# Two attention stages of a four-layer tower rewritten as paired flows, and the projections of four attentions issued in pairs

## The chip, the cores and the metric

The kernel runs on one core of a Trainium2 chip (TensorE, VectorE, ScalarE, GpSimd and the DMA queue of SyncE; PE, DVE, ACT, POOL and SP in the profile). The metric is the device time of one execution in microseconds.

## The reference

64 sequences of 256 token ids go through an embedding and four layers, each an attention and a feed-forward part on 64 channels, all in float32. Every part is `h = h + part(layernorm(h))`. The four attentions that the change touches, cut to their shapes:

```python
# second_attention: 8 heads of 64 channels, strictly causal, row 0 gives zeros
q, k, v = x @ Wq + bq, x @ Wk + bk, x @ Wv + bv          # 64 -> 512 each
att = softmax(where(j >= i, -inf, q k^T / 8));  att[row 0] = 0
out = (att v) @ Wu + bu                                  # 512 -> 64
# expert_attention: 4 heads of 16 channels, 4 query sets, causal, no 1/sum mask
sx = x @ hl_w.T + hl_b;  q = sx wq[n, e];  k = sx wk[n];  v = sx wv[n]
# third_attention: 8 heads of 32 channels, odd-causal mask
# second_routed_attention: rmsnorm, 4 query heads and 2 key heads of 16, rotary, causal
q = q * cos + rotate_half(q) * sin;  k = k * cos + rotate_half(k) * sin
```

## The kernel before

The rows of `h` are worked in 32 groups of 512 rows (GT = 4 tiles of 128; two sequences of 256). The stages run one after the other: embedding, first_attention, first_mixture, second_attention, expert_heads (expert_attention, then a feed-forward), third_attention, third_layer_block (second_routed_attention, then second_mixture), last_attention, third_mixture, store. Each stage is a block with one program for each engine; semaphores (class `Count`) tie them.

For a group, `Front` makes statistics (DVE, with the power -0.5 on POOL), normalised rows `xn` (DVE), four transposes on PE and a move by ACT into `K.xU`, channels by rows. With `dup` the 64 channels stand twice, on partitions 0 to 63 and 64 to 127; without it the upper half is zeros or unused. Projections are "jobs": a matmul from `K.xU` into a PSUM bank, and a move out of it by ACT or DVE with the bias.

There are three orders of work around this.

- `attention_stage` (L939, used by second_attention L1669): for a group twelve units of 512 score columns, one after the other. A unit is scores, masks (bf16), maximum (DVE L546), exponentials (ACT L572), four transposes (PE L521), a move (ACT L581), values (PE L530, 65 columns, of which the last is the sum), reciprocal and product on DVE. The contraction is over 128 partitions, of which 64 are zeros in `kT`. Behind the units come twelve projections of 512 columns (L1685, L1689, L1694), and then the tail: 16 transposes (L1155), four moves (L1168), 16 products (L1161).
- `piped_stage` (L698, used by second_routed_attention L1721): the same units, eight of 384 score columns, with the projections of the next group placed between them.
- `Flow` (L1238, used by expert_attention L1890 and third_attention L2201): a step takes a pair of units, one from partitions 0 to 63 and one from 64 to 127, in two banks. `pe_scores` (L1310) issues the scores of both in turn and then the masks (L1323). The exponentials of a scaled flow also give the sums (L1379), POOL divides the probabilities (L1408), and `lag` steps later they are transposed (L1332) and moved, one of the pair by ACT and one by DVE (L1396). Values are then multiplied with the weights `vt` as the stationary operand, in column groups of the array (L2250: four of 32), so that the result comes out transposed and needs no transposes in its tail (L2268). A table `place` puts each job at a (step, slot): slots 0, 1 and 2 lie ahead of, between and behind the two transposes of a step; negative steps are those of the group before. On every engine the jobs of a slot are handled at that slot, in order: each projection alternates between banks 6 and 7 and waits until the job that had its bank has been moved.

A step of `Flow.tensor` before:

```python
self.pe_scores(pe, g, u, s)
for slot in range(3):
    for job in self.at.get((s, slot), ()):
        self.tensor_job(pe, job, g, u)
    if slot < 2: ... self.pe_turn(pe, gg, uu, t, slot)
```

## Time and profile before

| | |
|---|---|
| median of 3 runs | 9929.32 us (9876.79, 9929.32, 16667.43) |
| profiled execution | 9886.03 us, span 9883.9 us, granted TensorE clock 0.901 |
| PE busy | 8321.5 us (84%) |
| DVE / ACT / POOL busy | 5753.9 (58%) / 4391.2 (44%) / 2016.9 us |
| second_attention | about 1795 to 3340 us |
| expert_attention | about 3356 to 4952 us |
| third_attention | about 5537 to 6447 us |
| second_routed_attention | about 6460 to 7465 us |

The span is the profiled execution's work on the core; its time is 2.1 us longer. The page gives busy shares of the whole; what a stage is worth is read from its own stretch. In a timeline a row's first number is its start, the second its length to the end of its last instruction, which runs on while the next begins (matmuls overlap), so the cost of a matmul group is taken from start to start. A row of busy time by stretch gives the stretch and its length, the busy time of PE, PE's weight loads, DVE, ACT and POOL with the number of records, then the granted TensorE clock (1 is 2.4 GHz), the DMA share and GB/s. A float32 matmul leaves two records, a float32 transpose and a bf16 matmul one each.

### The profile page before, as it was taken

To read this page: it belongs to the slowest core of one execution; us is meant where nothing else is said; L and a number is where in the kernel's file an instruction comes from. 1 tells how busy PE (TensorE), PEld (TensorE's weight loads), DVE (VectorE), ACT (ScalarE), POOL (GpSimd) and SP (SyncE) were. 2 spreads that over 40 slices of the span, in tenths; PEclk is the share of its full clock that TensorE was granted. 3 is DMA by queue.
4 is the path that set the end of the run, shared out by engine and by line. 5 is a ranking of instruction groups with operands and counts; after the bars stand their busy time and mean duration, and the time that the engine had idled before them with its cause. 6 is when DMAs were issued, how large, how long until landed. Compare 5 with 4: busy or idle time off the path is not lost. (4 is left out here: it accounts for less than half of the span.)

```text
span 9883.9 us, 185729 instructions
## 1 busy us (share of the span) xinstructions
PE 8321.5 (84%) x56883; PEld 6112.2 (62%) x56883; DVE 5753.9 (58%) x16173; ACT 4391.2 (44%) x10755; POOL 2016.9 (20%) x2233
## 2 busy tenths in 40 slices
PE   2777999899999899999932699978888888778998
PEld 0555777777777666666622466656665655445776
DVE  1555777554455566766644566655556676554554
ACT  0222444455555566766711488833333333223443
POOL 5112555100000000000023355410002222101222
PEclk9667999999999999999966799988888999667999
DMA  1000000000000000000000000000000000000000
GB/s 27 0 0 0 0 0 0 0 0 0 0 0 0 12 1 2 1 2 1 1 0 0 1 0 0 0 0 0 0 0 0 0 0 0 0 0 0 0 0 17
DMA packets 22402, 16.85 MB, mean 2 GB/s; under 512 B 20784, under 2 KB 20912, under 8 KB 21680
## 3 DMA queue, kind: packets, MB, share of 16 engines
q1 hardware_dynamic: 18096, 13.49, 0.4%
q8 instruction: 167, 2.74, 0.1%
q0 software_dynamic: 4096, 0.27, 0.1%
q14 instruction: 43, 0.35, 0.0%
HBM read 9.55 MB, written 4.19 MB: 1 GB/s over the span
## 5 line engine op out<-in xcount | busy, mean ns | idle before, releaser
L2430 PEld LDWEIGHTS bank<-weights,f_hidden 128*128 128x128 f32 x10240 | 1250.7, 194 | 297.3 <-DVE f_weighted L2651 147.1
L2430 PE MATMUL bank<-weights,f_hidden 128*128 128x64 f32 x10240 | 1321.9, 277 | 0.0
L221 POOL TENSOR_SCALAR rwork<-mv 128x4 f32<-128x4 f32 x370 | 84.3, 228 | 5049.1 <-DVE mv L197 4940.6
L2406 PE MATMUL bank<-f_xT,weights 64*128 64x512 f32 x3624 | 1007.3, 648 | 108.6 <-DVE f_hidden L2660 58.3
L2488 ACT ACTIVATE f_hidden<-bank,weights 128x512 f32<-128x512 f32 x1032 | 652.5, 683 | 973.1 <-PE bank L2406 973.1
L572 ACT ACTIVATE probs<-bank,negmax 128x128 f32<-128x128 f32 (+1 forms) x1546 | 548.7, 418 | 1137.0 <-DVE negmax L546 698.1
L1349 DVE TENSOR_REDUCE negmax<-bank 128x2 f32<-128x512 f32 (+2 forms) x1280 | 754.9, 631 | 415.7 <-PE bank L1323 410.2
L530 PE MATMUL bank<-values,probsT 128*128 128x65 f32 (+1 forms) x5132 | 737.3, 288 | 69.8 <-ACT probsT L581 68.6
L530 PEld LDWEIGHTS bank<-values,probsT 128*128 128x128 f32 x5132 | 704.6, 212 | 133.6 <-ACT probsT L581 114.6
L2528 POOL TENSOR_TENSOR f_sum<-f_sum,f_weighted 128x512 f32<-128x512 f32 x416 | 526.8, 1266 | 1252.5 <-DVE f_weighted L2651 1248.0
L546 DVE TENSOR_REDUCE negmax<-bank 128x4 f32<-128x512 f32 (+2 forms) x906 | 424.5, 495 | 477.2 <-PE bank L513 433.0
L1381 ACT ACTIVATE probs<-bank,negmax 128x128 f32<-128x128 f32 (+1 forms) x2048 | 688.1, 453 | 15.7 <-DVE negmax L1349 15.5
L1332 PE MATMUL bank<-weights,probs 128*128 128x128 f32 x4608 | 634.3, 275 | 21.0 <-issue 18.3
L1332 PEld LDWEIGHTS bank<-weights,probs 128*128 128x128 f32 x4608 | 535.5, 143 | 187.1 <-issue 156.9
L511 PE MATMUL bank<-a_kT,a_qT 128*128 128x256 f32 (+1 forms) x2304 | 542.1, 375 | 97.4 <-DVE values L1653 95.9
L1396 ACT ACTIVATE probsT<-bank 128x512 f32<-128x512 f32 (+1 forms) x640 | 364.9, 570 | 317.2 <-PE bank L1332 314.9
L1408 POOL TENSOR_TENSOR probs<-probs,rden 128x256 f32<-128x256 f32 (+1 forms) x512 | 412.3, 827 | 435.3 <-DVE rden L1358 435.3
L2651 DVE TENSOR_TENSOR f_weighted<-bank,f_weights 128x512 f32<-128x512 f32 x512 | 353.0, 689 | 235.1 <-PE bank L2430 196.8
L1320 PE MATMUL bank<-f_kT,f_qT 64*128 64x128 f32 (+1 forms) x4096 | 445.6, 348 | 45.0 <-issue 41.8
L511 PEld LDWEIGHTS bank<-a_kT,a_qT 128*128 128x128 f32 x2304 | 389.9, 211 | 134.7 <-DVE values L1653 100.2
L2406 PEld LDWEIGHTS bank<-f_xT,weights 64*128 64x128 f32 x3624 | 293.9, 190 | 289.9 <-DVE f_hidden L2660 116.2
L1396 DVE COPY probsT<-bank 128x512 f32<-128x512 f32 (+1 forms) x640 | 402.6, 629 | 113.8 <-PE bank L1332 108.3
(331 smaller groups left out, 15634.3 us busy)
## 6 DMA issues: line engine op xcount, KB each, us to landing
out<-h SPq DMA_DIRECT2D x8, 512.0 KB, 6.7
turn_rows<-in_turns,ids POOLq DMA_INDIRECT x128, 2.4
weights<-in_image SPq DMA_DIRECT2D x1, 1296.0 KB, 8.0
weights<-in_image SPq DMA_DIRECT2D x1, 1284.5 KB, 15.1
weights<-in_image SPq DMA_DIRECT2D x1, 1240.0 KB, 8.9
weights<-in_image SPq DMA_DIRECT2D x1, 1189.0 KB, 11.5
masks_in<-in_masks SPq DMA_DIRECT2D x1, 960.0 KB, 4.9
weights<-in_image SPq DMA_DIRECT2D x1, 816.5 KB, 5.3
```

Of the source, the lines that this page charges most:

```text
L511: ins = pe.matmul(b[:, c:c + w], lhsT, rhs, start=n == 0 or not unit.masks, stop=not unit.masks, skip_group_check=True)
L530: ins = pe.matmul(K.bank[OB[t % 2]][:, n * unit.vw:(n + 1) * unit.vw], self.pT[:, t % 2, blk * P:(blk + 1) * P], val, start=m == 0, stop=m ...
L572: ins = a.activation(self.p[:, s % self.RP, c + m * w:c + (m + 1) * w], src[:, c + m * w:c + (m + 1) * w], ACT.Exp, bias=self.nm[:, s % 4, ...
L1320: ins = pe.matmul(b[:, c:c + w], lhsT, rhs, start=n == 0, stop=False, skip_group_check=True)
L1332: ins = pe.transpose(K.bank[TURN_BANKS[k]][:, c:c + P], self.p[:, self.slot(u, t, self.RP), k, c:c + P], K.W("ident"))
L1349: ins = v.tensor_reduce(self.nm[:, t % 4, k, r:r + n], b[:, c:c + n * w].rearrange("p (a b) -> p a b", a=n), AX.X, ALU.max, negate=True)
L1381: ins = a.activation(self.p[:, s, k, x], b[:, x], ACT.Exp, bias=self.nm[:, t % 4, k, r:r + 1])
L1396: ins = eng.activation(self.pT[:, s, k, 0:n], src, ACT.Copy) if who == "act" else eng.tensor_copy(self.pT[:, s, k, 0:n], src)
L2406: return pe.matmul(out[:, :], w[r, (c // 2) * P:(c // 2 + 1) * P], xs[u][r, :], start=True, stop=True)
L2430: ins = pe.matmul(bank[:, at:at + C], hT[:, c % R, j * P:(j + 1) * P], self.w2[:, w * C:(w + 1) * C], start=(opens and j == 0 and e == 0) ...
L2488: a.activation(hT[:, c % R, :], z[:, :], ACT.Relu, bias=self.b1[:, c:c + 1]).then_inc(hr.sem, 1)
L2528: p.tensor_tensor(acc[:, u, :, :, :].rearrange("p a b c -> p (a b c)"), (acc[:, u, :, :, :] if m else first[:, :, :, :]).rearrange("p a b ...
```

## The change

second_attention and second_routed_attention become flows (six and four steps a group, with values in two column groups of 64 and in four of 32). `Front` writes the channels twice in all four attentions, the weights of a pair of projections lie on the two halves of the partitions, and the two jobs of a pair follow each other in a new slot -1. On PE that slot lies between the scores and the masks of a step; on DVE it lies ahead of the maxima, on ACT ahead of the first move. In third_attention the jobs are reordered from q k v, q k v to q q, k k, v v; in second_routed_attention the plain and the turned weights are the two halves. The diff, cut to its core:

```diff
@@ class Flow @@
-        for b in banks:
+
+    def pe_masks(self, pe, u, t):
+        K, pair = self.K, self.pair(u, t)
+        for b in [K.bank[b] for b in SCORE_BANKS[t % 2]]:
             for c, w, m in pair.masks:
...
@@ Flow.tensor @@
-                for slot in range(3):
+                for slot in range(-1, 3):
                     for job in self.at.get((s, slot), ()):
                         self.tensor_job(pe, job, g, u)
-                    if slot < 2:
+                    if slot == -1 and self.runs(g):
+                        self.pe_masks(pe, u, s)
+                    if 0 <= slot < 2:
@@ Flow.vector @@
                 normalise(g, s, -1)
+                for job in self.at.get((s, -1), ()):
+                    self.move_job(v, "vec", job, g, u)
@@ second_attention @@
-    front = Front(K, "ln", (1e-5,))
+    front = Front(K, "ln", (1e-5,), dup=True)
...
+        def qjob(u, c):
+            return ("vec", lambda pe, b, g: pe.matmul(b[:, :], K.W("a1_q")[half(c), c // 2 * P:(c // 2 + 1) * P], K.xU[half(c), :], start=True, stop=True),
...
+        def pvjob(u, s, mp):
...
+                for a in range(2):
+                    m = 2 * mp + a
+                    for t, blk, kb, at in ((3 * s, m, 0, 0), (3 * s + 1 + mp, 2 * a, 0, P), (3 * s + 1 + mp, 2 * a + 1, 1, P)):
+                        for p in range(2):
+                            ins = pe.matmul(b[C * p:C * p + C, a * SEQ + at:a * SEQ + at + P], vt[u][:, 2 * s + kb, 2 * m + p, :],
+                                            f.pT[:, f.slot(u, t, f.RT), p, blk * P:(blk + 1) * P],
...
+        place = {("val", 0): (0, -1), ("val", 1): (0, -1), ("val", 2): (1, -1), ("val", 3): (1, -1), ("front", 0): (-5, 2),
+                 ("proj", 0): (-4, -1), ("proj", 1): (-4, -1), ("proj", 2): (-3, -1), ("proj", 3): (-3, -1), ("proj", 4): (-2, -1),
+                 ("proj", 5): (-2, -1), ("proj", 6): (-1, -1), ("proj", 7): (-1, -1),
+                 ("pv", 0): (4, 1), ("pv", 1): (5, 1), ("pv", 2): (7, 1), ("pv", 3): (8, 1), ("tail", 0): (9, 1)}
...
-    attention_stage(K, "a1", 2, front, make)
+    flow_stage(K, 2, front, make)
@@ second_routed_attention @@
+            return ("vec", lambda pe, b, g: pe.matmul(b[:, :], K.W(w)[0:C, :], K.xU[0:C, :], start=True, stop=True),
...
+            return ("vec", lambda pe, b, g: pe.matmul(b[:, :], K.W(w)[C:P, :], K.xU[C:P, :], start=True, stop=True), mv)
...
+        place = {("pv", 0): (4, 2), ("front", 0): (-3, 2), ("proj", 0): (-2, -1), ("proj", 1): (-2, -1), ("pv", 1): (6, 1),
+                 ("proj", 2): (-1, -1), ("proj", 3): (-1, -1), ("proj", 4): (-1, 1), ("tail", 0): (7, 2)}
...
-    piped_stage(K, 5, front, 5, make)
+    flow_stage(K, 5, front, make)
@@ expert_attention @@
-                 ("front", 0): (-9, 0), ("proj", 0): (-8, 0), ("proj", 1): (-7, 0), ("proj", 2): (-6, 0), ("proj", 3): (-5, 0),
-                 ("proj", 4): (-5, 2), ("proj", 5): (-4, 0), ("proj", 6): (-3, 0), ("proj", 7): (-2, 0)}
+                 ("front", 0): (-9, 0), ("proj", 0): (-7, -1), ("proj", 1): (-7, -1), ("proj", 2): (-5, -1), ("proj", 3): (-5, -1),
+                 ("proj", 4): (-4, -1), ("proj", 5): (-4, -1), ("proj", 6): (-3, -1), ("proj", 7): (-3, -1)}
@@ third_attention @@
-                "proj": [[f(u, c) for c in range(2) for f in (qjob, kjob, vjob)] for u in range(2)],
+                "proj": [[f(u, c) for f in (qjob, kjob, vjob) for c in range(2)] for u in range(2)],
...
-        place = {("front", 0): (-5, 0), ("proj", 0): (-5, 2), ("proj", 1): (-4, 0), ("proj", 2): (-4, 2), ("proj", 3): (-3, 0),
-                 ("proj", 4): (-3, 2), ("proj", 5): (-2, 0), ("pv", 0): (7, 2), ("pv", 1): (11, 1), ("tail", 0): (12, 1)}
+        place = {("front", 0): (-5, 0), ("proj", 0): (-4, -1), ("proj", 1): (-4, -1), ("proj", 2): (-3, -1), ("proj", 3): (-3, -1),
+                 ("proj", 4): (-2, -1), ("proj", 5): (-2, -1), ("pv", 0): (7, 2), ("pv", 1): (11, 1), ("tail", 0): (12, 1)}
```

**PE, second_attention.** Before, the middle of a group: one unit's scores, masks and transposes, and the values of the unit before (128x65).

```order
L511 MATMUL bank1<-a1_kT,a1_qT 128x256 x2
L513 MATMUL bank1<-masks 128x128 x2
L518 REGISTER_ALU
L521 MATMUL bank3<-weights,probs_2910 128x128 x4
L530 MATMUL bank6<-values_2891,probsT_2911 128x65 x4
L511 MATMUL bank2<-a1_kT,a1_qT 128x256 x2
L513 MATMUL bank2<-masks 128x128 x2
```

After, a step of the flow with two value projections (L1706) and a values job of twelve 64x128 matmuls (L1721).

```order
L1320 MATMUL bank2<-a1_kT1,a1_qT1 128x256
L1320 MATMUL bank3<-a1_kT1,a1_qT1 128x256
L1320 MATMUL bank2<-a1_kT1,a1_qT1 128x256
L1320 MATMUL bank3<-a1_kT1,a1_qT1 128x256
L1706 MATMUL bank6<-weights,xT_upper 128x512
L1706 MATMUL bank7<-weights,xT_upper 128x512
L1326 MATMUL bank2<-masks 128x128 x2
L1326 MATMUL bank3<-masks 128x128 x2
L1335 MATMUL bank4<-weights,probs_2891 128x128 x4
L1721 MATMUL bank6<-probsT_2892,a1_values0 64x128 x12
L1335 MATMUL bank5<-weights,probs_2891 128x128 x4
```

The units are now in pairs, the projections stand between scores and masks, and each values job covers four score blocks of both halves.

**PE, third_attention.** Before, from the first key projection (L2227, into bank 7) to the value projection (L2235) behind it; between them the masks, two transposes and the tail's product.

```order
L2227 MATMUL bank7<-xT_upper,weights 128x512
L1329 REGISTER_ALU
L1330 REGISTER_ALU
L1332 MATMUL bank4<-weights,probs_8434 128x128 x2
L1421 ISA
L2268 MATMUL bank6<-weights,a2_outT 128x64 x8
L1329 REGISTER_ALU
L1332 MATMUL bank5<-weights,probs_8434 128x128 x2
L1421 ISA
L2235 MATMUL bank7<-weights,xT_upper 128x256 x2
```

After, both key projections (L2320) in one step, and both value projections (L2328) in the next, into the same two banks.

```order
L2320 MATMUL bank7<-xT_upper,weights 128x512
L1424 REGISTER_ALU
L2320 MATMUL bank6<-xT_upper,weights 128x512
L1326 MATMUL bank2<-masks 128x256
L1326 MATMUL bank3<-masks 128x256
...
L1424 ISA
L2328 MATMUL bank7<-weights,xT_upper 128x256 x2
L1424 REGISTER_ALU
L2328 MATMUL bank6<-weights,xT_upper 128x256 x2
```

The second value projection now stands behind the move of the second key projection, which is one of two in a row on ACT.

## Rows read from the trace of the kernel before

**Rows 1.** The page: busy time of PE over the span.

```profile
PE 8321.5 (84%) x56883; PEld 6112.2 (62%) x56883; DVE 5753.9 (58%) x16173; ACT 4391.2 (44%) x10755; POOL 2016.9 (20%) x2233
```

**Rows 2.** Busy time by stretch: first attention, the four stages, last attention.

```profile
270.00:910.00 640.00, 488.29 (x1879) 344.85 (x1879) 382.71 (x1632) 147.96 (x286) 119.62 (x190) 0.67 0.00 0
1795.00:3340.00 1545.00, 1484.77 (x9752) 1203.68 (x9752) 767.55 (x2260) 809.40 (x1833) 41.73 (x66) 0.98 0.00 0
3356.00:4952.00 1596.00, 1500.36 (x13216) 1053.92 (x13215) 1102.34 (x2211) 1097.84 (x2896) 39.19 (x62) 0.98 0.01 1
5537.00:6447.00 910.00, 850.12 (x8316) 600.56 (x8316) 598.08 (x1588) 748.45 (x2656) 449.53 (x574) 0.99 0.00 0
6460.00:7465.00 1005.00, 824.83 (x4935) 658.92 (x4935) 566.07 (x1995) 328.10 (x879) 83.91 (x134) 0.87 0.00 0
8440.00:9060.00 620.00, 447.68 (x1573) 301.15 (x1574) 300.47 (x991) 162.49 (x293) 58.21 (x89) 0.63 0.00 0
```

**Rows 3.** Timeline of PE, second_attention: start us, us, line, op.

```profile
2310.11 1.05 PE L530 MATMUL bank<-values,probsT 128*128 128x65 f32 x8
2311.00 1.08 PE L511 MATMUL bank<-a_kT,a_qT 128*128 128x256 f32 x4
2311.92 0.27 PE L513 MATMUL bank<-masks 128*128 128x128 bf16 x2
2312.03 0.61 PE L521 MATMUL bank<-weights,probs 128*128 128x128 f32 x4
2312.47 1.00 PE L530 MATMUL bank<-values,probsT 128*128 128x65 f32 x8
...
2327.10 1.02 PE L1694 MATMUL bank<-weights,xT_upper 128*128 128x512 f32 x2
2327.96 1.91 PE L1155 MATMUL bank<-weights,a_o_sb 128*128 128x128 f32 x16
2330.91 3.76 PE L1161 MATMUL bank<-weights,outT 128*128 128x64 f32 x32 [1.04 <-ACT outT L1168]
2334.50 1.11 PE L511 MATMUL bank<-a_kT,a_qT 128*128 128x128 f32 x8
```

**Rows 4.** Timeline of PE, third_attention.

```profile
5902.76 1.10 PE L2235 MATMUL bank<-weights,xT_upper 128*128 128x256 f32 x4 [0.76 <-ACT a_kT L2228]
...
5907.36 1.13 PE L1320 MATMUL bank<-a_kT,a_qT 64*128 64x256 f32 x8
5908.43 0.60 PE L1323 MATMUL bank<-masks 128*128 128x512 bf16 x2
...
5912.74 1.52 PE L2250 MATMUL bank<-probsT,a_values 128*32 128x128 f32 x48
5914.18 0.71 PE L1320 MATMUL bank<-a_kT,a_qT 64*128 64x128 f32 x8
5914.83 0.39 PE L1323 MATMUL bank<-masks 128*128 128x256 bf16 x2
```

**Rows 5.** Timeline of the other engines, third_attention.

```profile
5908.03 2.74 ACT L2228 ACTIVATE a_kT<-bank,weights 32x512 f32<-32x512 f32 x4
5908.94 1.29 DVE L1349 TENSOR_REDUCE negmax<-bank 128x2 f32<-128x512 f32 x2 [1.64 <-PE bank L1323]
...
5911.41 0.47 ACT L1379 ACTIVATE probs<-bank,negmax 128x256 f32<-128x256 f32 x1
...
5911.88 0.47 ACT L1379 ACTIVATE probs<-bank,negmax 128x256 f32<-128x256 f32 x1
```

**Rows 6.** Timeline of DVE, second_routed_attention: rotary part of the keys, maxima of a unit.

```profile
6920.18 0.69 DVE L1754 TENSOR_TENSOR r_t<-bank,weights 128x512 f32<-128x512 f32 x1 [0.20 <-PE bank L1759]
...
6920.90 2.78 DVE L1757 TENSOR_TENSOR r_kT<-r_t 32x512 f32<-32x512 f32 x4
...
6926.30 0.61 DVE L546 TENSOR_REDUCE negmax<-bank 128x1 f32<-128x128 f32 x2
```

**Rows 7.** Timeline of PE, expert_attention: the turn of the loop.

```profile
4114.23 1.16 PE L1320 MATMUL bank<-f_kT,f_qT 64*128 64x128 f32 x16 [2.98 <-issue]
```

263 lines of the change are left out of this document (160 added, 103 removed).

## The prediction

> **What bounds the kernel now.** I read the page first: PE is busy for 84% of the span, DVE for 58%, ACT for 44% [rows 1]. That is an average, so the second view is the busy time by stretch [rows 2]. Second, expert and third attention keep PE busy for 96, 94 and 93% of their stretches at a granted clock of 0.98 and 0.99 (nearly always the 2.4 GHz level); second routed attention for 82% at 0.87. ACT reaches 82% in third attention (748 of 910), DVE 69% in expert attention. So in three of the four stages PE's own work is the time, and an edit is worth what it takes off PE until ACT or the order between engines ends last. With 32 groups and some 15 us ahead of the first scores, a group takes 49.4 us in expert attention, 27.9 in third, 31.0 in second routed; second attention has 33 rounds of projections, so 1545 / 33 = 46.8. Third came the timeline of PE, start to start [rows 3, 4], because a busy matmul row runs into the next one.
>
> **Second attention, PE's sum before.** [rows 3]: two score matmuls of 256 columns 0.92, two masks 0.11, four transposes 0.44 (0.11 each), four value matmuls 0.89, a 512-column projection 0.86 (2327.10 to 2327.96), 16 tail transposes 16 x 0.11 = 1.8, 16 products 2334.50 - 2330.91 = 3.6 (0.22 each, although only 64 columns wide). A group: 12 projections 10.3, scores 12 x 0.93 = 11.2, masks 1.7, transposes 12 x 0.44 = 5.3, values 12 x 0.89 = 10.7, tail 1.8 + 3.6, front 0.4: 45.0. With the 1.04 that PE waits for outT and some 0.7 of small waits that is the 46.8.
>
> **Second attention after.** Six steps. In third attention two pairs of 256-column scores take 5908.43 - 5907.36 = 1.07, and two pairs of 128 columns 5914.83 - 5914.18 = 0.65 [rows 4]. Run one after the other, four 256-column matmuls would take 4 x 0.43 = 1.71, so the halves do run side by side, and 1.07 - 0.86 = 0.21 is lost once per visit. An early step here has four pairs of 128 columns, 4 x 0.22 + 0.21 = 1.07 too. Scores: 6 x 1.07 = 6.4. Masks 1.7, transposes 5.3, front 0.4, product 3.6 stay. Values: four jobs of twelve 64x128 matmuls. The nearest row is 24 matmuls in four column groups of 32, 5914.18 - 5912.74 = 1.44 [rows 4]; twelve in two groups occupy the array as long, 1.44 each, 5.8 in all. If the two groups did not overlap it would be 12 x 0.22 = 2.6 each, 10.6. Projections: six pairs. A pair costs between 0.86 (full overlap, no switch) and 1.72 (none); I take 1.0, near the scores, since waits and register instructions stand between the two: 6.0. The sum is 29.2.
> The Trainium skill, "TensorEngine Tiling (Array Packing)", Key Properties, says that changing the tiling mode drains TensorE. The 0.21 per visit in third attention agrees with it. By that rule, projections put between scores and masks pay no second drain, 0.86 a pair, and the group would be 28.4 in place of 29.2.
>
> What is not hidden: on PE, the transposes of the front are moved by ACT only behind both exponentials of step 1, and DVE's step 0 carries statistics, two value moves, two maxima, a probability move and the normalisation, about 6 us against PE's 3. I work out a stall of 1.5 us at step 2, where the query projections need the moved rows, and leave 1.0 for the rest; third attention with the same structure loses 7% of 27.9, 1.9, beside its matmuls. ACT: third attention has the same 32 exponentials a group and 748 / 32 = 23.4 busy; here four key moves take the place of eight pieces of 2.74 / 4 = 0.69 [rows 5] (-2.7), two value moves more (+1.2): about 22. Exponentials follow each other 0.47 apart with the sum read between them [rows 5]. DVE: 598 / 32 = 18.7, four more moves of 0.69 (+2.8): 21.5. POOL, 450 / 32 = 14 in third attention, as much here. None reaches PE. A group: 29.2 + 2.5 = 31.7; I take 31.5. Gain (46.8 - 31.5) x 32 = 490. The bounds: 29.2 (no stall; -570) and, with no overlap in values and projections, 29.2 + 4.8 + 4.3 + 2.5 = 40.8 (-190).
>
> **Second routed attention.** PE after, from the same prices: scores 4 x (0.22 + 0.43 + 0.21) = 3.4, masks 0.9, 24 transposes 2.6, values 2 x 0.8, two pairs 2.0, value projection and product 8 x 0.22 = 1.8, front 0.4: 12.7. So PE no longer bounds it. The chain goes over DVE, whose work is in one order: from the key pair in PSUM the rotary products and the four adds, 2 x 0.69 + 2.78 = 4.2 [rows 6], now stand ahead of the maxima of step 2 (0.6 for a unit, 1.2 for the pair [rows 6]); the query pair waits for the second key bank, so its products and add follow; then the maxima of step 3, the tail, and for the next group statistics, first and second normalisation, each with a trip to POOL that other work covers. DVE's busy time is 566 / 32 = 17.7 a group now [rows 2]; the 16 reciprocals and products of the units go (about -2.8), four moves of 384 columns (2.0, from 0.64 for 512), four reciprocals (0.6) and the normalisation to twice the width (0.8) come: 18.3. Between the second normalisation and the key products nothing on DVE runs: transposes, ACT's move and the pair, 0.4 + 0.7 + 1.0 with the hand-overs 2.5. 20.8 a group. That is at 2.4 GHz. Where PE waits more, the clock is lower: 0.67 in first attention with 76% busy, 0.63 in last attention with 72% [rows 2], against 0.87 here. I expect 0.65 to 0.8, which makes 12.7 into 16 to 20 of PE time and lengthens the few PE links of the chain; I take 24.5. Ends: 20.8, and 31.0 (nothing gained, DVE's burst ahead of the maxima felt in full). Gain 6.5 x 32 = 208, between 0 and 326.
>
> **Third attention.** Four q and k projections 3.4 and four 256-column-pair value matmuls 1.7 become three pairs, 3.0: 2.1 less. But ACT now moves both key halves in one burst, 2 x 2.74 = 5.5 [rows 5], and each value job waits for its bank: already before, the one behind a key move waited 0.76 [rows 4]. From the start of the burst PE has masks, two transposes and the next scores, about 2.2 us; then the first value job waits 0.5 and the second, behind the end of the burst at 5.5, another 1.9, and the two no longer overlap (+0.7). So 2.1 less, 0.7 + 2.4 more, 0.8 of the old wait gone; without the burst nothing would be against it, but ACT's 23.4 is a floor. That would be 28.1. With less work on PE the other old waits (1.1) can shrink too, since they are waits for PE's lateness as well as for ACT; I take 27.0, 0.9 less: 29 us. Between 25.0 and 29.0 (-93 to +35).
>
> **Expert attention.** Eight projections of 0.86 to 0.9, 7.0, become four pairs, 4.0: 3.0 less. Against it, the key move (four pieces) now holds the bank that the back transposes of the same step want, about 1 us. The turn of the loop, 2.98 us of "issue" every two groups [rows 7], stays. 49.4 - 2.2 = 47.2: 70 us. Between 0 and -100.
>
> **Sum.** -490 - 208 - 29 - 70 = -797 against the profiled execution, 9886 (span 9884, 2 us around it): 9089. That execution lies 0.4% under the median of the runs shown, 9929, of which one run is far off; 9876 to 9929 are the others. The set-up of the stages (memsets of keys that go, smaller weights) is a few us and hidden or lost in this.
>
> **The rivals.**
> 1. The chain, not PE, sets second attention too. DVE's step 0 and ACT's late move of the front cost more than 2.5: 34.5 a group, and second routed at its low clock 28. 9089 + 3 x 32 + 3.5 x 32 = 9297. For it: PE waits come where a step's work is uneven, steps 0 and 3 differ by 3 against 7 us of PE here. Against: third attention, with the same form, waits 1.9.
> 2. The loop of second attention turns like that of expert attention: 3 us and a part of the next step, 4 us each of 15 times [rows 7]: +60, 9149. The body has some 1220 PE instructions by two groups (records and others), third attention's 1130 without such a row, expert attention's 1870 with one.
> 3. Pairs of projections do not overlap, as separate jobs with waits between: 0.7 more in 6, 3, 4 pairs of the PE-bound stages, 13 x 0.7 x 32 = 290, 9380. Against: the scores of a pair overlap though issued in turn.
> 4. On the other side: with half of the array's work gone, the clock falls in the dense stages to what first attention has, 0.67. Second attention's 29.2 would be 43.6, third attention's (26.0 - 2.1) 35.7, expert attention's 43.4 64.8; with second routed at 30: (-3.2 + 7.8 + 15.4 - 1.0) x 32 = +608, 10494. It would be slower than before from a mean clock below about 0.78 in these three. For it: the two attentions with the most waiting have that clock. Against: these stages stay over 90% busy, and third and expert attention have 0.98 and 0.99 with paired scores.
> The Trainium skill, "TensorE: Matmul & The Clock Gate", Part 1, says that the throttled state is the default and that activity releases it. Rows 2 agree in their order: the less PE waits, the higher the clock. By that rule second routed attention is the stage at risk, up to its 31.0 a group, which would give 9297.
>
> **How the numbers follow.** My forecast, 9089, 0.62; rival 1 0.18; rival 2 0.10; rival 3 0.07; rival 4 0.03. The forecast's own range, from +-2 us a group in second and second routed attention, is 8960 to 9210. For 8 in 10 I reach to rival 1: 8940 to 9300. A measurement of this kernel tells about 2% from no change, that is below 9690 for faster. Only rival 4 ends above: slower 0.03; within 2% 0.01; faster 0.96.
>
> **What would show it.** In the profile after: second attention near 1010 us with PE over 90% busy at 0.98; a pair of projections 0.9 to 1.1 from start to next start, a values job of twelve near 1.44; in third attention a wait of the second value job for ACT's key move; in second routed attention PE at 60 to 80% busy with a lower clock than 0.87, and DVE without gaps. Wrong would be: values jobs of 2.6, waits of PE over 3 us a group in second attention, or third attention slower than 910 us by more than 35.

## The result, and the profile after

The changed kernel takes 9393 us (median of 4 runs, 9379 to 9405), the kernel before beside it 9913 (median of 4; one of them, 16667 us, is far off and left out of the ratio). The ratio is 0.949 with a 95% interval of 0.945 to 0.952: faster by 5.1%, where 9089 us and a range of 8940 to 9300 had been forecast. The profiled execution has a span of 9376.5 us, 507 less than before; the forecast was 797 less. PE's busy time fell by 724 us, more than the span.

The page's busy time of PE, and the busy time by stretch (second, expert, third, second routed attention, then second_mixture; columns as in [rows 2]), here from the first instruction of a stage to the first of the next:

```profile
PE 7597.1 (81%) x55440; PEld 5407.6 (58%) x55632; DVE 5707.1 (61%) x15118; ACT 4306.7 (46%) x11851; POOL 2643.1 (28%) x3117
```

```profile
1792.00:2920.00 1128.00, 991.47 (x9154) 723.01 (x9219) 690.00 (x1542) 694.24 (x2529) 431.67 (x448) 0.98 0.01 2
2920.00:4563.00 1643.00, 1438.07 (x13244) 1069.12 (x13307) 1108.90 (x2230) 1121.52 (x2911) 39.33 (x63) 0.96 0.01 2
5123.00:6117.00 994.00, 881.69 (x8256) 621.08 (x8319) 616.98 (x1612) 762.74 (x2656) 452.13 (x578) 0.94 0.00 0
6117.00:6979.00 862.00, 662.52 (x4220) 426.89 (x4220) 595.52 (x1678) 326.42 (x1280) 320.83 (x639) 0.75 0.00 0
6979.00:7949.00 970.00, 845.17 (x5033) 557.49 (x5034) 673.90 (x1557) 322.45 (x522) 257.02 (x262) 0.95 0.00 0
```

Against the same stretches of before (1556, 1625, 924, 1004 and 988 us; [rows 2] has four of them with rounder bounds):

| stage | before | after | measured | forecast |
|---|---|---|---|---|
| second attention | 1556 | 1128 | -428 | -490 |
| expert attention | 1625 | 1643 | +18 | -70 |
| third attention | 924 | 994 | +70 | -29 |
| second routed attention | 1004 | 862 | -142 | -208 |
| second_mixture, not changed | 988 | 970 | -18 | 0 |
| the rest | | | -7 | 0 |

So the two rewritten stages brought most of what they should, and the two in which only pairs were formed became slower. In none is PE over 90% busy any more: 88, 88, 89 and 77%, against 96, 94, 93 and 82% [rows 2].

What PE waits for in second attention, 1000 us or 29 groups (line, releaser: us in total, times, longest):

```profile
PE bank L1721 <- DVE a_values L1707: 54.5, 29, 1.9
PE bank L1721 <- issue: 14.2, 41, 0.4
PE bank L1721 <- ACT a_kT L1703: 10.2, 29, 0.4
PE bank L1326 <- issue: 9.2, 58, 0.2
PE bank L1721 <- DVE a_qT L1699: 7.3, 17, 0.5
```

That is 3.7 us a group with the small ones, not 2.5. L1721 is a values job; it stands behind a pair of projections, the pair has taken both job banks, 6 and 7, and the values job waits until one of the pair is moved. PE's timeline of steps 0 and 1 (to be held against [rows 3]):

```profile
2214.36 1.03 PE L1706 MATMUL bank<-weights,xT_upper 64*128 64x512 f32 x4
2215.55 0.38 PE L1326 MATMUL bank<-masks 128*128 128x512 bf16 x1 [0.16 <-issue]
2215.76 1.04 PE L1335 MATMUL bank<-weights,probs 128*128 128x128 f32 x8
2216.73 1.14 PE L1320 MATMUL bank<-a_kT,a_qT 64*128 64x256 f32 x8
2217.70 1.02 PE L1706 MATMUL bank<-weights,xT_upper 64*128 64x512 f32 x4
2218.66 0.40 PE L1326 MATMUL bank<-masks 128*128 128x128 bf16 x4
...
2221.74 1.53 PE L1721 MATMUL bank<-probsT,a_values 128*64 128x128 f32 x24 [1.85 <-DVE a_values L1707]
2223.20 0.66 PE L1335 MATMUL bank<-weights,probs 128*128 128x128 f32 x4
```

The unit prices were right: a pair of 512-column projections 2218.66 - 2217.70 = 0.96 (1.0 forecast), scores with no drain behind them 0.97, a values job 2223.20 - 2221.74 = 1.46 (1.44 forecast). The wait of 1.85 is made by DVE and POOL; the same stretch on them:

```profile
2217.91 0.66 DVE L1399 COPY probsT<-bank 128x512 f32<-128x512 f32 x1
2218.07 2.04 POOL L1411 TENSOR_TENSOR probs<-probs,rden 128x512 f32<-128x512 f32 x2 [1.23 <-DVE rden L1361]
2218.48 2.22 DVE L235 TENSOR_SCALAR xn<-h,mv,rstd 128x128 f32 x4
2220.63 1.27 DVE L1707 TENSOR_TENSOR a_values<-bank,weights 128x512 f32<-128x512 f32 x2
```

The value projections lie in their banks at 2218.7, but DVE normalises the next group until 2220.7 before it moves them. And the normalisation is slow. Groups of instructions by shape, L235 in second attention and then in expert attention (busy, mean ns):

```profile
L235 DVE TENSOR_SCALAR xn<-h,mv,rstd 128x128 f32 x116 | 64.3, 613 | 0.0
```

```profile
L235 DVE TENSOR_SCALAR xn<-h,mv,rstd 128x128 f32 x112 | 31.1, 342 | 0.0
```

The same instruction takes 613 ns where POOL divides probabilities and 342 where it does not. Of the four, the first takes 0.71 us, the second 1.08, and the last two 0.59 together, as POOL's second product ends at 2220.11:

```profile
2218.48 0.71 DVE L235 TENSOR_SCALAR xn<-h,mv,rstd 128x128 f32 x1
```

```profile
2220.11 0.59 DVE L235 TENSOR_SCALAR xn<-h,mv,rstd 128x128 f32 x2
```

This DVE instruction, which reads and writes SBUF, stands still while a POOL product runs: it ends 0.08 us behind POOL's each time (2219.19 and 2220.19 behind 2219.11 and 2220.11), and POOL's 1.04 us does not grow. The copy out of PSUM (L1399) that lies beside the first product is not held up: 0.66 us. The Trainium skill, "SBUF — State Buffer", "SBUF: two separate sides", says that the two share a port pair as an exclusive lock held for a whole instruction, not as a split of bandwidth. The trace agrees: the stretched instructions end with POOL's.

Third attention, PE (to be held against [rows 4]):

```profile
5482.45 2.08 PE L2320 MATMUL bank<-xT_upper,weights 64*128 64x512 f32 x4
5484.47 0.39 PE L1326 MATMUL bank<-masks 128*128 128x256 bf16 x2
...
5489.20 1.52 PE L2328 MATMUL bank<-weights,xT_upper 64*128 64x256 f32 x4 [1.54 <-ACT a_kT L2321]
5491.05 0.63 PE L1326 MATMUL bank<-masks 128*128 128x512 bf16 x1 [0.34 <-issue]
5491.47 1.86 PE L1335 MATMUL bank<-weights,probs 128*128 128x128 f32 x8
```

The key pair takes 2.02 us, not 0.96: its second product waits for the tail's bank and runs alone. DVE has read that bank at 5482.21, but the kernel counts it free only behind the addition to `h` that follows (L2371, done at 5483.30), and the second product starts at 5483.44. Such a wait now stands between scores and masks, so the maxima wait too. The value pair waits 1.54 for ACT's eight key pieces, and behind that wait the eight transposes take 1.80 (5491.47 to 5493.27) instead of 0.96: the granted clock in that stretch is 0.51, the lower level. 27 of 31 groups show transposes of 1.5 to 1.8 us there. The key burst itself, on ACT (before: [rows 5]):

```profile
5483.51 5.54 ACT L2321 ACTIVATE a_kT<-bank,weights 32x512 f32<-32x512 f32 x8 [1.49 <-PE bank L2320]
```

Expert attention, PE's waits over 1400 us or 28 groups (L1320 with "issue" is the turn of the loop, [rows 7]):

```profile
PE bank L1320 <- issue: 59.5, 14, 4.6
PE bank L2077 <- ACT f_kT L2040: 37.2, 28, 1.3
PE bank L2057 <- DVE f_qT L2015: 35.7, 27, 1.4
PE bank L1911 <- ACT f_outT L1914: 22.6, 27, 0.8
```

The two waits in the middle, for f_kT and f_qT, are new, 73 us. The turn looks longer (4.25 us a time against 2.9), but the kernel before had 1.3 more at its first transposes behind each turn (18.3 us in 14 times), which is gone: 59.5 in both.

Second routed attention, PE and DVE:

```profile
6541.01 1.06 PE L274 MATMUL bank<-weights,xn 128*128 128x128 f32 x4 [4.25 <-DVE xn L236]
6542.00 1.65 PE L1320 MATMUL bank<-r_kT,r_qT 64*128 64x128 f32 x8
```

```profile
6538.94 1.92 DVE L236 TENSOR_SCALAR xn<-x,rstd 128x128 f32 x4 [0.33 <-POOL rstd L223]
```

PE waits 4.25 us for a normalisation that takes 1.92, beside POOL again (its four instructions take 0.42, 0.65, 0.43 and 0.65 us, the four POOL products beside them 0.41, 0.62, 0.41 and 0.62). Then PE works at the lower level (granted clock 0.51 from 6541.0 to 6543.6): these scores take 1.44 start to start, those of the step before it 0.85.

### The profile page after: what moved, and what is told of

It reads as the page before. It is cut to its first block and busy times, and to the rows that moved or that the text cites. A ratio compares the mean times of both kernels' runs of the same rounds, so it can differ in the third digit from the quotient of the medians.

```text
span 9376.5 us, 183554 instructions
## 1 busy us (share of the span) xinstructions
PE 7597.1 (81%) x55440; PEld 5407.6 (58%) x55632; DVE 5707.1 (61%) x15118; ACT 4306.7 (46%) x11851; POOL 2643.1 (28%) x3117
## 5 line engine op out<-in xcount | busy, mean ns | idle before, releaser
L1411 POOL TENSOR_TENSOR probs<-probs,rden 128x512 f32<-128x512 f32 (+2 forms) x1408 | 1046.7, 769 | 1521.4 <-DVE rden L1361 1209.2
L1352 DVE TENSOR_REDUCE negmax<-bank 128x2 f32<-128x512 f32 (+4 forms) x2176 | 1146.5, 573 | 365.1 <-PE bank L1326 233.6
L1382 ACT ACTIVATE probs<-bank,negmax 128x128 f32<-128x128 f32 (+1 forms) x2560 | 1050.4, 430 | 335.7 <-DVE negmax L1352 334.7
L1335 PE MATMUL bank<-weights,probs 128*128 128x128 f32 x6912 | 1057.3, 290 | 12.4 <-POOL probs L1411 10.3
L1399 ACT ACTIVATE probsT<-bank 128x512 f32<-128x512 f32 (+2 forms) x960 | 541.3, 564 | 894.1 <-PE bank L1335 889.6
L1335 PEld LDWEIGHTS bank<-weights,probs 128*128 128x128 f32 x6912 | 831.4, 150 | 123.5 <-issue 59.8
L1384 ACT ACTIVATE probs<-bank,negmax 128x128 f32<-128x128 f32 (+1 forms) x2048 | 689.2, 446 | 97.0 <-DVE negmax L1352 94.4
L1399 DVE COPY probsT<-bank 128x512 f32<-128x512 f32 (+2 forms) x960 | 603.2, 628 | 209.7 <-PE bank L1335 201.0
L1382 ACT ACTIVATION_READ_ACCUMULATOR probs<-bank,negmax 128x1 f32 x2560 | 552.0, 216 | 0.0
L1320 PE MATMUL bank<-f_kT,f_qT 64*128 64x128 f32 (+1 forms) x4096 | 460.4, 357 | 62.8 <-issue 59.5
L1320 PE MATMUL bank<-a_kT,a_qT 64*128 64x128 f32 (+1 forms) x4096 | 473.5, 356 | 2.2 <-ACT a_kT L1703 1.2
L1326 PE MATMUL bank<-masks 128*128 128x128 bf16 (+2 forms) x2752 | 427.0, 265 | 35.5 <-issue 35.1
```

Of the source, the lines that this page charges most:

```text
L1320: ins = pe.matmul(b[:, c:c + w], lhsT, rhs, start=n == 0, stop=False, skip_group_check=True)
L1326: ins = pe.matmul(b[:, c:c + w], K.wb[:, 0, :], m, start=False, stop=True, skip_group_check=True)
L1335: ins = pe.transpose(K.bank[TURN_BANKS[k]][:, c:c + P], self.p[:, self.slot(u, t, self.RP), k, c:c + P], K.W("ident"))
L1352: ins = v.tensor_reduce(self.nm[:, t % 4, k, r:r + n], b[:, c:c + n * w].rearrange("p (a b) -> p a b", a=n), AX.X, ALU.max, negate=True)
L1382: ins = a.activation(self.p[:, s, k, x], b[:, x], ACT.Exp, bias=self.nm[:, t % 4, k, r:r + 1], accum_out=self.sums[:, s, k, r:r + 1])
L1384: ins = a.activation(self.p[:, s, k, x], b[:, x], ACT.Exp, bias=self.nm[:, t % 4, k, r:r + 1])
```

## The experiments

The length of a stage is here from its first to its last own instruction: 1116, 1629, 981 and 860 us for second, expert, third and second routed attention of the changed kernel. Where a kernel leaves a stage alone its length repeats: 1112 to 1118, 1628 to 1632, 979 to 981. Second routed attention varies more, 845 to 873 in twelve profiles. Each kernel was profiled once and its stage is read from that; three were also timed. Line numbers move by a few where lines are added. Each kernel's name (e1, best1) stands at its result.

### Third attention

```diff
-"proj": [[f(u, c) for f in (qjob, kjob, vjob) for c in range(2)] ...
+"proj": [[f(u, c) for c in range(2) for f in (qjob, kjob, vjob)] ...
-("proj", 0): (-4, -1), ("proj", 1): (-4, -1), ("proj", 2): (-3, -1), ...
+("proj", 0): (-5, 2), ("proj", 1): (-4, 0), ("proj", 2): (-4, 2), ...
```

> Third attention alone gets back its old places (slots behind the masks) and its order q k v, q k v; halves and doubled channels stay as in the changed kernel. Bank theory (the pairs gain nothing there because each second job waits for its bank, and the waits stand ahead of the masks): the stage goes from 983 us back to between 890 and 930, the whole from 9376 to about 9310. Rival (the doubled channels and the products on half the rows cost the time themselves): the stage stays above 965.

Measured (e1): 937 us, the whole 9353. That lies between the two ranges, near the theory's: the places cost 44 of the 70 us. Most of the rest is seen where a half-row projection stands alone between masks and transposes, in the kernel before and in this one (PE):

```profile
5904.44 0.39 PE L1323 MATMUL bank<-masks 128*128 128x256 bf16 x2
...
5905.53 1.04 PE L1332 MATMUL bank<-weights,probs 128*128 128x128 f32 x8
```

```profile
5500.81 0.39 PE L1326 MATMUL bank<-masks 128*128 128x256 bf16 x2
5501.14 1.12 PE L2316 MATMUL bank<-xT_upper,weights 64*128 64x512 f32 x2
5502.19 1.09 PE L1335 MATMUL bank<-weights,probs 128*128 128x128 f32 x8
```

The projection takes 1.05 us instead of 0.86 and the masks ahead of it 0.33 instead of 0.23: 0.29 for going to half the rows and back (1.38 against 1.09 from masks to transposes). Three of the six projections stand so; 3 x 0.29 x 32 = 28. Against the kernel before the stage is 27 us longer (937, 909).

```diff
-"proj": [[f(u, c) for f in (qjob, kjob, vjob) for c in range(2)] ...
+"proj": [[f(u, c) for f, c in ((qjob, 0), (kjob, 1), (kjob, 0), (qjob, 1), (vjob, 0), (vjob, 1))] ...
```

> In third attention the pairs are q0 with k1, k0 with q1 and v0 with v1: the eight key pieces on ScalarE come in two halves a step apart. Theory (the burst of 5.5 us holds the banks and the rest of ScalarE's work): the wait of 1.5 us for a_kT ahead of the second value job goes, the stage from 981 us to 940-965. Rival (ScalarE's sum counts, not where the pieces stand): 970 or more.

Measured (e4): 875 us, 106 less than the changed kernel and better than either expected; the whole 9297. The value pair, its wait and the transposes behind it (PE, this kernel):

```profile
5502.70 1.14 PE L1320 MATMUL bank<-a_kT,a_qT 64*128 64x256 f32 x8
5504.30 1.34 PE L2328 MATMUL bank<-weights,xT_upper 64*128 64x256 f32 x8 [0.47 <-ACT a_kT L2321]
5505.80 0.38 PE L1326 MATMUL bank<-masks 128*128 128x512 bf16 x1 [0.16 <-issue]
5506.02 1.04 PE L1335 MATMUL bank<-weights,probs 128*128 128x128 f32 x8
5506.98 1.14 PE L1320 MATMUL bank<-a_kT,a_qT 64*128 64x256 f32 x8
```

From these scores to the masks behind the value pair it is 3.10 us, where the changed kernel takes 5.39 (5485.66 to 5491.05): both products find their banks after a wait of 0.47 and run side by side. The transposes are back at 0.96, 0.84 less. The two mixed pairs overlap in part, 1.64 and 1.61 us for 1.66 and 2.02, 0.4 less. That is 3.5 a group, 113 us; 106 were measured. A group takes 26.9 (30.5 in the changed kernel, 27.9 before), what the forecast had for the changed kernel. The edit repairs what the change had done to the order of the moves.

### The masks first

```diff
                     self.pe_scores(pe, g, u, s)
+                    self.pe_masks(pe, u, s)
...
-                    if slot == -1 and self.runs(g):
-                        self.pe_masks(pe, u, s)
```

> In all flows the masks are issued with the scores again and the jobs of slot -1 behind them, so that a pair of projections is a visit to half-row products of its own between masks and transposes. If such a visit costs 0.2 us by itself: a pair goes from 0.96-1.0 to 1.15-1.2 from start to next start, second attention from 1116 us to 1145-1165, the whole 70 to 100 us longer. Rival (what costs is that the masks, and with them the maxima, stand behind the bank waits): third attention goes from 981 to under 960, second attention is not longer, the whole is at or under 9376.

Measured (e5): the whole 9523, 145 more. Second attention 1213 (+97), expert 1646 (+17), third 1011 (+30). Second routed attention takes 857, within its spread. The rival falls: issuing the pairs inside the scores' visit is worth its place in the other three stages. A pair costs 1.06 instead of 0.96, and scores and masks 0.1 more each, as PE now changes to half the rows and back twice: 2.46 from scores to transposes instead of 2.16, six times a group, 1.8 us. That is less than the 3.0 measured; the rest is longer waits (4.4 us a group in place of 3.7) and the clock: in 15 of 30 groups the values job behind the 1.9 wait now runs at the lower level (granted clock 0.50), 2.75 start to start instead of 1.46.

```profile
2221.39 2.83 PE L1720 MATMUL bank<-probsT,a_values 128*64 128x128 f32 x24 [1.91 <-DVE a_values L1706]
2224.14 0.77 PE L1335 MATMUL bank<-weights,probs 128*128 128x128 f32 x4
```

The Trainium skill, "TensorEngine Tiling (Array Packing)", Key Properties, with its drain at each change of the tiling mode, had made 0.86 of a pair inside the visit; the runs put a visit of its own at 0.3 more, and the pair inside the scores' visit at 0.96.

### Second attention

```diff
-            return slice(C * (c % 2), C * (c % 2) + C)
+            return slice(0, C)
```

> In second attention all projections use rows 0 to 63, so the two of a pair can't run side by side (the odd projections take the weights of the even ones: part of the computation is changed). If PE's own work sets the end there: a pair goes from 0.96 to 1.7, 6 pairs and 32 groups give 140 more, the stage 1240 to 1270. Rival (waits between the engines set it and take part of this up): 1116 to 1200.

Measured (e11): 1179 us (+63). A pair takes 1.81 instead of 0.96, 6 x 0.85 x 32 = 163 us more of work on PE, for 63 of time. About 84 of them fall into waits that were there: of 3.7 us a group only 1.1 are left (`ACT probsT` 22.9 us, the front's 7.5 in 29 groups); the other 16 are not accounted for. So the halves do run side by side, but of their worth only some 60 us reach the end: the engines behind PE set much of the time.

```diff
-("pv", 2): (7, 1), ("pv", 3): (8, 1), ("tail", 0): (9, 1)
+("pv", 2): (8, 1), ("pv", 3): (9, 1), ("tail", 0): (10, 0)
```

> In second attention the third and fourth values jobs and the tail go to steps 8, 9 and 10 (before 7, 8 and 9), so that none stands in the step in which VectorE moves the value projections late. Bank theory: the wait of 1.9 us a group goes, the stage from 1122 to 1060-1085. Rival (the chain over VectorE ends last anyway and the wait only moves): the stage stays above 1110.

Measured (e8): 1208 us (+92), the rival's side and worse. The wait for a_values at L1721 is gone, but the front's transposes now wait 0.7 for the same bank, ACT moves them behind two sets of exponentials, and the query pair waits 1.94 for ACT, every group, with a slower values job behind it (1.6 to 2.8 us where it was 1.46, in most groups). The wait only moved, to a costlier place.

```diff
-("val", 0): (0, -1), ("val", 1): (0, -1), ("val", 2): (1, -1), ("val", 3): (1, -1)
+("val", 0): (0, 0), ("val", 1): (0, 0), ("val", 2): (1, 0), ("val", 3): (1, 0)
```

> In second attention the value projections of steps 0 and 1 go from slot -1 to slot 0: on PE behind the masks, on VectorE behind the maxima. Theory (VectorE's order in steps 0 and 1 holds back the maxima and by them everything): two visits of 0.2 us more, but the stage goes from 1116 us to 1080-1105 and the wait of 1.9 us for a_values shrinks below 1. Rival (VectorE's sum in these two steps counts, not its order): 1116 to 1140, the wait stays over 1.5.

Measured (e10): 1134 us (+18), wait 2.1. The rival holds: DVE's order between maxima and value moves gains nothing, and the two visits more, 0.3 us each by e5, make 19 us as an estimate, all that was lost.

```diff
-for f in (qjob, kjob) for n in range(2)]
+for f, n in ((qjob, 0), (kjob, 1), (kjob, 0), (qjob, 1))]
```

> In second attention a pair is one query and one key projection (q0 with k1, k0 with q1), so that its two banks are emptied by VectorE and ScalarE side by side and not one after the other by one engine. Theory (the values jobs wait for the first bank of a pair, which comes no sooner): 1116 us goes to 1100-1116. Rival (the burst of two moves on one engine is what delays maxima and probability moves): under 1090.

Measured (e9): 1114 us. As the theory had it: here, with two moves a pair and no old bank to wait for, mixing gains nothing.

```diff
-("pv", 0): (4, 1), ("pv", 1): (5, 1), ("pv", 2): (7, 1), ("pv", 3): (8, 1), ("tail", 0): (9, 1)
+("pv", 0): (4, 2), ("pv", 1): (5, 2), ("pv", 2): (7, 2), ("pv", 3): (8, 2), ("tail", 0): (9, 2)
```

> In second attention the values jobs and the tail go from slot 1 to slot 2 of their steps, behind the second transposes, and so 0.4 us later. Bank theory: the four waits of 0.35-0.45 ahead of L1721 shrink under 0.1, the 1.9 to 1.4, the stage from 1116 us to 1070-1100. Rival (the jobs' banks are then emptied later, and the projection pair of the next step waits instead): 1110 or more.

Measured (e3): 1098 us (-18), the upper end of the theory. The waits ahead of L1721 are gone, and half of them is paid elsewhere: a pair behind a values job now finds one bank full and takes 1.64.

```profile
2200.87 1.71 PE L1702 MATMUL bank<-xT_upper,weights 64*128 64x512 f32 x4
2202.51 0.40 PE L1326 MATMUL bank<-masks 128*128 128x128 bf16 x4
```

Then the normalisation. `normalise(g, s, "maxima")` is called on VectorE behind the moves of slot -1 and ahead of the maxima, `normalise(g, s, "sums")` ahead of the reciprocal:

```diff
-marks={"stats": (0, -1), "norm": (0, 2)}
+marks={"stats": (0, -1), "norm": (1, "maxima")}
-"norm0": (0, 1), "norm1": (1, 0)}
+"norm0": (0, 1), "norm1": (1, "sums")}
```

> Only the place of a normalisation on VectorE changes. Second attention: from the end of step 0, where GpSimd divides probabilities at the same time, to step 1 behind the value moves and ahead of the maxima. Second routed attention: the second normalisation to before the reciprocal of the sums that sets GpSimd off. Theory (VectorE and GpSimd hold each other up: 0.61 us for a tile of 64 channels twice, against 0.34 in expert attention where GpSimd is idle): the mean of L235 in second attention goes to 0.30-0.42, the wait of 1.85 for a_values falls below 0.6, the stage goes from 1116 us to 1055-1080; L236 goes from 0.54 to about 0.3 and second routed attention from 860 to 830-850. Rival (the double width costs, wherever it stands): the means stay within 10%, and the stages within 15 us.

Measured (e12): the means go to 342 and 281 ns as expected. Second routed attention takes 813 us (-47, more than expected; 32 less than the shortest of the twelve). PE's wait for the normalised rows is shorter (72 us in 600 instead of 90), and in 15 of 31 groups the scores behind it take 0.9 us, as at the higher clock level; in the changed kernel 4 of 31 come near that. So part of the gain is the clock's. Second attention takes 1148 (+31): the mark also orders POOL, whose power for the normalisation then stood behind its two products, and DVE waited 42 us for it. The next kernel leaves POOL's part in step 0:

```diff
-marks={"stats": (0, -1), "norm": (0, 2)}
+marks={"stats": (0, -1), "rstd": (0, 2), "norm": (1, "maxima")}
```

> In second attention VectorE's normalisation stands behind the value moves and ahead of the maxima of step 1, as in the kernel before this one, but GpSimd's power for it stays in step 0, ahead of its probability products. Second routed attention is as in the changed kernel. Theory (the wait of 1.9 us for a_values is made by the normalisation in front of the value moves, half of it by GpSimd's holding VectorE up): no wait for rstd, L235 at 0.34, the wait for a_values under 0.5, the stage from 1116 us to 1055-1085. Rival (what is taken from step 1 is lost behind the transposes of the front, since ScalarE moves them late as well): 1105 or more.

Measured (e15): 1086 us (-30), PE at a clock of 1.00. The wait for a_values is gone, and 1.3 of its 1.9 us comes back at the query pair, where PE now waits for ACT's move of the front:

```profile
L235 DVE TENSOR_SCALAR xn<-h,mv,rstd 128x128 f32 x116 | 32.1, 341 | 0.0
```

```profile
PE bank L1700 <- ACT xT_upper L287: 37.0, 29, 1.3
```

It lies just above the theory's range, and below the rival's: the cause of the wait was as stated, and a second chain, DVE to PE to ACT and back, stood 0.6 us behind it.

### Expert attention

```diff
-("proj", 0): (-7, -1), ("proj", 1): (-7, -1), ... ("proj", 6): (-3, -1), ("proj", 7): (-3, -1)
+("proj", 0): (-8, 0), ("proj", 1): (-7, 0), ... ("proj", 6): (-3, 0), ("proj", 7): (-2, 0)
```

> Expert attention alone gets back its old places; the loop body keeps its number of instructions on every engine (690 on PE, 280 on VectorE, 293 on ScalarE). Theory (the longer turn of the loop comes from the number of instructions, the bank waits eat the pairs): the stage stays at 1610 to 1650 and the turn at 4 us or more. Rival (the places make both): the turn goes back to 3.0 us and the stage to 1575 to 1600.

Measured (e2): 1647 us (+19). The two bank waits are gone and PE's turn is at 2.8 us again with the number of instructions kept, as the rival said; yet the stage is longer: the projections stand alone again, and those between masks and transposes take 1.05 us for 0.86 (3723.66 to 3724.71). Against the kernel before it is 37 us more with the same work in the same places; seven of the eight stand so, 7 x 0.19 x 32 = 43 as a rough sum (the masks ahead of them cost more too, and PE's waits fell by some 12 us in 28 groups).

```diff
+class Own:
+    def count(self, name):
+        return self.K.count(f"{self.tag}_{name}")
...
+        K = Own(K, own) if own else K
...
-                       marks={"stats": (0, -1), "norm": (0, 2)})
+                       marks={"stats": (0, -1), "norm": (0, 2)}, own="a1")
```

> Second attention counts on semaphores of its own; nothing else is changed. In expert attention fewer registers have to be computed for waits: the loop body goes from 280 to 255 instructions on VectorE, 293 to 269 on ScalarE, 690 to 680 on PE. If the number of instructions sets the turn of the loop there: its issue time goes from 4.0-4.6 us back to 3.0, the instruction queue's packets in the stage from 149 to under 20, the stage from 1621 to about 1575. Rival (the turn follows from the new places and jobs): the stage stays within 8 us of 1621.

Measured (e6): expert attention 1629 us, unchanged to 0.1; PE's turn 4.7 us. With 25 instructions less on VectorE the instruction queue q14 moved 69 packets over the 1400 us instead of 139, and VectorE's own wait at the turn (62.5 us of "issue" ahead of L194) was gone, but PE's was not, and VectorE now waited longer ahead of its maxima (134 us instead of 66, for what the profile calls remote). VectorE's and ScalarE's number of instructions is not what changed the stage. On PE only ten of 690 went, so this run says little of PE's own number; e2 does, where PE's turn fell to 2.8 with its number kept.

```diff
-                *[qjob(u, e) for e in range(E)],
                 ("act", kproduct, ...), ("vec", vproduct, ...),
+                *[qjob(u, e) for e in range(E)],
```

> In expert attention the key and value projections go to step 7 and the query pairs to steps 8 and 9, so that no back transposes stand behind the key pair with its four pieces on ScalarE. Theory (the wait of 1.3 us for f_kT ahead of L2077 was lost, 37 us in all): the stage goes from 1629 us to 1590-1605. Rival (the query pair then holds the same bank, and VectorE's late move makes the same wait, as ahead of L2057): 1620 or more.

Measured (e16): 1644 us (+15), the rival's side. The wait for f_kT is gone and the one for f_qT ahead of L2057 grew to 52 us. In both orders the pair that shares a step with a values job has the wait behind it.

### Second routed attention

```diff
-("pv", 1): (6, 1)
+("pv", 1): (7, 0)
```

> In second routed attention the second values job goes from step 6 slot 1 to step 7 slot 0, so that the query pair finds its second bank free and runs side by side. Bank theory: the wait of 0.9 us for r_outT and some 0.7 of serial product go, and the stage goes from 860 us to 815-840. Rival (the chain over VectorE ends last anyway): 850 to 870.

Measured (e13): 866 us. No gain, the wait goes over to DVE's r_t and r_kT (1.3 and 1.2 us): the rival.

```diff
         if cls == "front":
+            for _ in range(self.fill):
+                pe.matmul(self.K.bank[self.bank[cls, n]][:, :], self.K.wb[:, 0, :], self.K.wb[:, 1:5, :].rearrange("p a c -> p (a c)"), ...)
             self.front.transpose(pe, gg, self.bank[cls, n])
```

> In second routed attention PE does twelve bf16 products of 512 columns into the front's bank ahead of the front's transposes (nobody reads them), while it would wait 4 us for the normalised rows. Clock theory (PE's low clock behind that wait lengthens the chain): the granted clock goes from 0.76 to over 0.9, transposes and the key pair behind it run at the higher level, the stage from 860 us (845 to 873 in the runs that leave it alone) to 800-835. Rival (the chain goes over VectorE and the clock is beside it, or the fill itself comes late): 845 or more.

Measured (e17): 821 us, 39 less than the changed kernel and 24 less than the shortest of twelve. The stage lies in the theory's range, the clock does not: it is 0.82 in the middle of the stage instead of 0.76, not 0.9, but it is up where it counts: the front's transposes and the scores behind them.

```profile
6539.90 2.75 PE L1460 MATMUL bank<-masks 128*128 128x512 bf16 x12
6543.56 0.63 PE L274 MATMUL bank<-weights,xn 128*128 128x128 f32 x4 [0.91 <-DVE xn L236]
6544.12 0.93 PE L1320 MATMUL bank<-r_kT,r_qT 64*128 64x128 f32 x8
```

The scores take 0.90 where they took 1.44 behind the bare wait, in all 31 groups; in the changed kernel 4 of 31 come near that. The later key wait (0.97) has no fill, and behind it PE is at the lower level again.

### Put together

> Third and expert attention as in the kernel before (places, weights, single channels), second and second routed attention as in the changed kernel with the normalisations clear of GpSimd. Third attention 910 us, expert attention 1610, second attention 1055-1080, second routed 830-850: the whole near 9376 - 71 - 18 - 48 - 20 = 9220, against 9393 of the changed kernel. Rival (the longer turn of expert attention comes from what runs before it, not from its own change): expert attention stays near 1629 and the whole near 9240.

Measured (best1): 9262 us, ratio to before 0.938 (0.935 to 0.941), 42 us over the sum. Second attention has e12's detour over POOL and took 1147, not 1055 to 1080; second routed attention took 799, third 910. The rival falls: expert attention in the old code took 1597 us here, 13 less than in the kernel before: its 1.3 us at the first transposes behind a turn are not there. Why was not tried.

> Second attention as in e15, third attention with mixed pairs as in e4, expert attention as in the kernel before, second routed attention with its second normalisation clear of GpSimd. By the stages: 1070 + 1600 + 875 + 805, the whole near 9376 - 46 - 29 - 106 - 55 = 9140, 9100 to 9180. If e15's rival holds: 9180 to 9200.

Measured (best2): 9176 us, ratio 0.927 (0.925 to 0.929), near the upper end. Stages 1086, 1595, 876, 812.

> best2 with the values jobs of second attention in slot 2 and the twelve fill products in second routed attention. If both add as they did to the changed kernel (-18 and -39): 9176 - 57 = 9119. If the normalisation clear of GpSimd and the later values jobs had removed the same wait, and GpSimd's relief and the clock the same chain: 9150 to 9180.

Measured (best3): 9132 us, ratio 0.924 (0.922 to 0.926). That lies between the two expectations. The fill adds 37 us (775 after 812; the code without it took 799 in best1, so 24 to 37), the later values jobs only 3 to what the moved normalisation gave (1083): these two had removed the same wait.

## Why the prediction was right and wrong

It was right in direction and in what it priced of pairs, scores and values, and 290 us too good in sum: the profiled execution took 9379 us. By its own steps:

- Second attention, PE's sum: 29.2 forecast. A group takes 34.3 (from one tail's products to the next), less 3.7 of waits 30.6. Mis-sized are the transposes: 6.9 us a group (2205.23 to 2237.22) where 5.3 was forecast, since four of them take 0.5 to 0.65 instead of 0.44 beside a values job or the tail; this looks like the drain again, which I had counted for scores alone.
- The hidden part there: 2.5 forecast, 3.7 measured. DVE's step 0 took 6.5 us where about 6 was forecast, with the normalisation stretched by POOL. I had placed the stall at step 2, behind the front; it stood in step 1, where a values job waits for a bank of the value projections, and DVE moves those only behind its normalisation. With that repaired (e15) 1.3 us appear exactly where the forecast had put its 1.5. The two steps make 2.8 us a group over the 31.5 taken, 90 us; the stage missed by 62, because the forecast had left a 33rd round of 47 us outside its groups and only 18 are there. That part was luck.
- Second routed attention: the chain over DVE sets most of it, as forecast. Mis-sized was DVE's normalisation beside POOL: making it clear of POOL gave 47 of the missing 66 us (e12; 32 to 60 by the spread of the unchanged stage), the clock's part included. The clock fell as forecast (0.65 to 0.8; 0.75). Of the 3.7 us a group that the forecast gave it, e17 gave back 1.2 (39 us) with the clock at 0.82; the rest was not measured.
- Third attention: the burst of ACT and the wait behind it were forecast (1.9; measured 1.54). The forecast's own terms came to 28.1 a group; it took 27.0, because the old waits "can shrink". They did not: PE's wait ahead of the values job grew from 0.7 to 1.0. What failed besides is the cost of the rest: I took every pair as overlapping and its waits as beside the chain. The second product of a pair also waits for a bank held by tail or values job (1.66 and 2.02 in place of 1.0), the wait stands ahead of the masks, and behind a wait of 1.5 us the transposes run at the lower clock level (1.80 for 0.96). A group took 30.5. The forecast had said that over 35 us slower would be wrong; it was 71 (981, 910).
- Expert attention: PE's own work fell by about 2.5 us a group where 3.0 was priced. Against it one bank wait of 1.0 was counted; two of 1.3 came, 73 us over 28 groups, with 0.4 of pauses ahead of masks, and the clock was 0.96 instead of 0.98. The forecast's own two terms, 3.0 and 1.0, give 64 us and not its 70.
- Second_mixture, whose code is the same, gained 18 us at a higher clock (0.95 against 0.93). Why was not tried.

The rivals: rival 1 named the size for second attention (34.5; 34.3), though its waits are half DVE's normalisation. Rival 2 did not come; second attention's loop turns without a row. Rival 3's time, 9380, is that of the profile, which is chance: its mechanism is not there in second attention, where pairs overlap (e11), and what breaks some of them elsewhere is a bank, not that they are separate jobs. Rival 4 did not come: 0.98 in second attention.

The misses have not one root but two that recur. A pair takes both job banks, so each job beside it waits for a move on another engine; the forecast named this in third attention, and for one pair in expert attention, and did not carry it through. It makes most of the miss in third attention (e4) and, by the waits in the trace, in expert attention (73 of 88 us; no run there kept the pairs and lost the waits), and it sets the place of the 1.9 wait in second attention. In second routed attention a bank was freed and nothing was gained (e13). There, and in the length of that 1.9 wait, the root is the other one: a normalisation priced as if POOL were idle.

## What to carry to other kernels

Before two operations are put side by side, count the buffers that both hold at once and ask of the next user which engine frees them and what stands ahead of that move in its queue; put the two moves of a pair on different engines where a wait stands behind them (106 us in third attention, nothing in second). Ask too at which instruction the kernel counts a buffer as free: the tail's bank here was read 1.1 us before it was released. Look at the same instruction in a stage where GpSimd is busy before taking its price for VectorE from one where it is not. A wait between scores and masks holds back the maxima, exponentials and transposes behind it, and in these runs it often cost in TensorE's clock as well.

## What the runs showed of the hardware

- A VectorE tensor_scalar from SBUF to SBUF stands still while a GpSimd product runs: 342 ns alone, 613 on average beside it, 708 and about 1080 singly; the GpSimd instruction keeps its 1.04 us, and a VectorE copy out of PSUM beside it its 0.66.
- TensorE worked at the lower of its two levels (1.2 GHz) right behind waits in stages whose granted clock is otherwise 0.94 to 0.98, and not always: behind the same wait of 1.8 to 1.9 us for a_values the values job took 1.46 us in 25 of 30 groups of the changed kernel and 2.75 in 15 of 30 groups of e5. Twelve products that nobody reads, put into a wait of 4 us, went with the higher level behind it in all 31 groups and with 39 us less. The Trainium skill, "TensorE: Matmul & The Clock Gate", Part 1, has activity release the throttle; e17's rows agree.
- A single projection on 64 rows between operations on 128 rows costs 0.2 us more than one on 128 rows of which 64 are zeros (1.05, 0.86), and 0.3 with the masks ahead of it.
- Which semaphores a stage counts on changed the number of register instructions in another stage's loop (280 to 255 on VectorE), and with it the packets of the instruction queue (139 to 69), but not the time.
